# Second attention: values as the stationary operand of the weighted sums, attention weights divided on ScalarE before they are transposed, half of the queries in the last key block

## The edit

The weighted sums swap their operands: the values are now the stationary side and the transposed weights of four heads stream past them (512 columns), so a block takes 3 matmuls where it took 12, and the result comes out already transposed. `turn_back` and `weighed` are gone. The division moves ahead of the transposes: ScalarE multiplies each head's `E` by its inverse sum in place (`divide`, 4 a group), and `spread` waits for `s_en`, set by it, where it waited for `s_e`. The copy of key block 2 moves from ScalarE to VectorE. In key block 3 only the later 64 queries of each head are copied, subtracted and multiplied, since the mask leaves no weight there for the others. The last group's sums are made in two halves of two heads, in two banks, and each half goes through its output weights by itself. The pieces of ScalarE and VectorE are put in another order.

```diff
-        ON = sb("ON", [P, REP1, HD1])
...
+        LATE = slice(P // 2, P)
+        shown = lambda r, k: four(r) if k < NKT - 1 else four(r)[:, :, LATE]
+
+        last = lambda s: bank[(6, 3)[s]][:, 0:2 * P]
         turned = lambda u, k: bank[(4, 5, 4, 5)[k] if u < KV1 - 1 else (4, 5, 1, 2)[k]]
...
+                def divide(u, h):
+                    act.wait_ge(s_sum, 2 * u + h // 2 + 1)
+                    act.activation(E[:, u % 2, h, :], E[:, u % 2, h, :], ACT.Copy, scale=rs[:, u % 2, h:h + 1]).then_inc(s_en, 1)
+
                 def high(u, k):
                     i = NKT * u + k
                     act.wait_ge(s_kT, i + 1)
                     if i >= 4:
                         act.wait_ge(s_pv, i - 3)
-                    act.activation(PTs[:, i % 4, 0, :], turned(u, k)[:, :], ACT.Copy).then_inc(s_phi, 1)
+                    act.activation(shown(PTs[:, i % 4, 0, :], k), shown(turned(u, k)[:, :], k), ACT.Copy).then_inc(s_phi, 1)
...
                 exps(1, 0)
                 exps(1, 1)
-                def turned_out(u):
-                    act.wait_ge(s_oT, u + 1)
-                    act.activation(OT[:, 0, REP1 * u:REP1 * u + REP1, :], four(bank[6][:, :]), ACT.Copy).then_inc(s_ohi, 1)
+                for h in range(REP1):
+                    divide(0, h)
+
+                def turned_out(u, h, n, src):
+                    act.activation(OT[:, 0, REP1 * u + h:REP1 * u + h + n, :], src.rearrange("p (h n) -> p h n", h=n), ACT.Copy).then_inc(s_ohi, 1)
 
                 for u in range(KV1):
+                    if u >= 1:
+                        act.wait_ge(s_pv, NKT * u)
+                        turned_out(u - 1, 0, REP1, bank[6][:, :])
                     high(u, 0)
-                    if u >= 1:
-                        turned_out(u - 1)
-                    for k in range(1, NKT):
-                        high(u, k)
+                    high(u, 1)
                     if u + 1 < KV1:
+                        divide(u + 1, 0)
+                        divide(u + 1, 1)
                         exps(u + 1, 2)
                         exps(u + 1, 3)
+                    high(u, 3)
                     if u + 2 < KV1:
                         exps(u + 2, 0)
                         exps(u + 2, 1)
-                turned_out(KV1 - 1)
+                    if u + 1 < KV1:
+                        divide(u + 1, 2)
+                        divide(u + 1, 3)
+                for s in range(2):
+                    act.wait_ge(s_pv, NKT * (KV1 - 1) + s + 1)
+                    turned_out(KV1 - 1, 2 * s, 2, last(s))
                 bring_table(p, act, ACT.Sqrt)
...
+                def high(u, k):
+                    i = NKT * u + k
+                    v.wait_ge(s_kT, i + 1)
+                    if i >= 4:
+                        v.wait_ge(s_pv, i - 3)
+                    v.tensor_copy(PTs[:, i % 4, 0, :], turned(u, k)[:, :]).then_inc(s_phv, 1)
+
                 def low(u, k):
                     i = NKT * u + k
-                    v.wait_ge(s_phi, i + 1)
-                    v.tensor_tensor(PTs[:, i % 4, 1, :], turned(u, k)[:, :], PTs[:, i % 4, 0, :], ALU.subtract).then_inc(s_plo, 1)
...
-                def attended(u):
-                    v.wait_ge(s_ohi, u + 1)
-                    hd = slice(REP1 * u, REP1 * u + REP1)
-                    v.tensor_tensor(OT[:, 1, hd, :], four(bank[6][:, :]), OT[:, 0, hd, :], ALU.subtract).then_inc(s_olo, 1)
+                def attended(u, h, n, src, done):
+                    v.wait_ge(s_ohi, done)
+                    hd = slice(REP1 * u + h, REP1 * u + h + n)
+                    v.tensor_tensor(OT[:, 1, hd, :], src.rearrange("p (h n) -> p h n", h=n), OT[:, 0, hd, :], ALU.subtract).then_inc(s_olo, 1)
...
-                def weighed(u):
-                    v.wait_ge(s_pv, NKT * (u + 1))
-                    v.tensor_tensor(ON[:, :, :], four(bank[6][:, :]), rs[:, u % 2, :].rearrange("p (h o) -> p h o", o=1).broadcast_to([P, REP1, HD1]),
-                                    ALU.mult).then_inc(s_on, 1)
-
                 for u in range(KV1):
+                    if u >= 1:
+                        attended(u - 1, 0, REP1, bank[6][:, :], u)
                     low(u, 0)
-                    if u >= 1:
-                        attended(u - 1)
+                    if u + 1 < KV1:
+                        inverse(u + 1, 0)
                     low(u, 1)
                     if u + 1 < KV1:
                         peak(u + 1, 2)
                         peak(u + 1, 3)
                         shift(u + 1, 1)
-                        inverse(u + 1, 0)
+                    high(u, 2)
                     low(u, 2)
-                    low(u, 3)
                     if u + 2 < KV1:
                         peak(u + 2, 0)
+                        peak(u + 2, 1)
+                        shift(u + 2, 0)
+                    low(u, 3)
                     if u + 1 < KV1:
                         inverse(u + 1, 1)
-                    if u + 2 < KV1:
-                        peak(u + 2, 1)
-                        shift(u + 2, 0)
-                    weighed(u)
-                attended(KV1 - 1)
+                for s in range(2):
+                    attended(KV1 - 1, 2 * s, 2, last(s), KV1 + s)
                 v.wait_ge(s_y, 1)
...
-                        pe.wait_ge(s_e, REP1 * (u + 1))
+                        pe.wait_ge(s_en, REP1 * (u + 1))
...
+                def weigh(u, k, out, h, n):
+                    own = slice(0, P) if k < NKT - 1 else LATE
+                    dst = out.rearrange("p (h n) -> p h n", h=n)[:, :, own]
+                    for i, (x, y) in enumerate(TERMS):
+                        mm = pe.matmul(dst, half(p.V[:, k, u * HD1:(u + 1) * HD1, :], y), four(PTs[:, (NKT * u + k) % 4, x, :])[:, h:h + n, own],
+                                       start=(k == 0 and i == 0), stop=(k == NKT - 1 and i == 2))
+                    return mm
+
                 def product(u, k):
-                    i = NKT * u + k
                     if k == 0 and u >= 1:
                         pe.wait_ge(s_olo, u)
-                    pe.wait_ge(s_plo, i + 1)
+                    pe.wait_ge(s_plo, NKT * u + k + 1)
                     if u == 0 and k == 0:
                         pe.wait_ge(p.ctx_sems["vlo"], TB)
                         pe.wait_ge(s_xq, 1)
-                    for h in range(REP1):
-                        for n, (x, y) in enumerate(TERMS):
-                            mm = pe.matmul(bank[6][:, h * P:(h + 1) * P], PTs[:, i % 4, x, h * P:(h + 1) * P], half(p.V[:, k, u * HD1:(u + 1) * HD1, :], y),
-                                           start=(k == 0 and h == 0 and n == 0), stop=(k == NKT - 1 and h == REP1 - 1 and n == 2))
-                    mm.then_inc(s_pv, 1)
-
-                def turn_back(u):
-                    pe.wait_ge(s_on, u + 1)
-                    for h in range(REP1):
-                        mm = pe.transpose(bank[6][:, h * P:(h + 1) * P], ON[:, h, :], p.identf[:, :])
-                    mm.then_inc(s_oT, 1)
-
-                def output(u):
-                    pe.wait_ge(s_olo, u + 1)
+                    weigh(u, k, bank[6][:, :], 0, REP1).then_inc(s_pv, 1)
+
+                def output(u, heads=range(REP1)):
+                    pe.wait_ge(s_olo, u + 1 + heads[0] // 2)
                     if u == 0:
                         pe.wait_ge(p.split_done, p.HAVE["WO"])
                         pe.wait_ge(s_xq, 2)
                         pe.wait_ge(p.loaded["sel"], 16)
                         for t in range(TB):
                             pe.matmul(bank[7][:, 0:D], p.sel[:, t, :], p.X[:, t, :], start=(t == 0), stop=False)
-                    for h in range(REP1 * u, REP1 * u + REP1):
+                    for h in [REP1 * u + h for h in heads]:
...
                     spread(u, 0)
-                    if u >= 1:
-                        turn_back(u - 1)
                     spread(u, 1)
...
-                spread(KV1 - 1, 0)
-                turn_back(KV1 - 2)
-                for k in range(1, NKT):
+                for k in range(NKT):
                     spread(KV1 - 1, k)
                 output(KV1 - 2)
-                for k in range(NKT):
-                    product(KV1 - 1, k)
-                turn_back(KV1 - 1)
-                output(KV1 - 1)
+                pe.wait_ge(s_e, H1)
+                pe.wait_ge(s_plo, NKT * KV1)
+                for s in range(2):
+                    for k in range(NKT):
+                        mm = weigh(KV1 - 1, k, last(s), 2 * s, 2)
+                    mm.then_inc(s_pv, 1)
+                for s in range(2):
+                    output(KV1 - 1, range(2 * s, 2 * s + 2))
```

(17 more changed lines are left out.)

## The computation

```python
# x: (4, 256, 256); 16 query heads, 4 key/value heads (4 query heads share one), head size 128
q, k, v = heads(x @ wq), heads(x @ wk), heads(x @ wv)     # q and k: RMS-normed, then rotary positions
k_full = repeat(concat([k_ctx, k]), 4)                    # 256 context keys, then 256 tokens
v_full = repeat(concat([v_ctx, v]), 4)
mask = concat([zeros(256, 256), causal(256, 256)])        # a token sees itself and earlier tokens
probs = softmax(q @ k_full.T / sqrt(128) + mask)
out = (probs @ v_full).reshape(B, L, 2048) @ wo
x = x + out
```

## The kernel as it stood

| | before |
|---|---|
| time, median of 3 runs | 213.45 us (213.36 to 214.92) |
| the profiled execution's own time | 213.35 us |
| its span (slowest core) | 211.4 us (cores: 203.3 to 211.4) |
| PE busy | 178.8 us, 85% |
| DVE busy | 134.0 us, 63% |
| ACT busy | 98.0 us, 46% |
| mean granted TensorE clock of that core | 0.952 |

### One profiled run, no edit

How to read it: one execution, slowest core, us unless ns; L and a number is a source line. 1 busy time by engine, 2 the same in 40 slices (tenths; PEclk the granted TensorE clock), 3 DMA queues, 4 the chain that set the end, 5 groups by cost and what they waited for, 6 DMA issues and landing times. The chain is left out here.

```text
span 211.4 us, 4057 instructions; the slowest of 8 cores (203.3 to 211.4 us)
## 1 busy us (share of the span) xinstructions
PE 178.8 (85%) x1568; PEld 130.7 (62%) x1568; DVE 134.0 (63%) x312; ACT 98.0 (46%) x203; POOL 104.7 (50%) x137
## 2 busy tenths in 40 slices
PE   6798920797996799779999988999957999999994
PEld 2476710464553576339984566878754889888872
DVE  7678720285675839875987586846724761856663
ACT  2574940274474253533548557565524374322310
POOL 8819880086599025321089999999953000000000
PEclk9999995599799589999999999999999999999999
DMA  4699869799700000039995000000000000000000
GB/s 133 115 260 262 302 152 251 229 329 317 307 7 0 0 3 0 0 85 344 342 379 172 0 0 3 0 3 0 2 3 0 0 3 3 0 0 5 0 0 25
DMA packets 12291, 21.33 MB, mean 101 GB/s; under 512 B 1808, under 2 KB 8081, under 8 KB 12017
## 3 DMA queue, kind: packets, MB, share of 16 engines
q1 hardware_dynamic: 11043, 20.20, 30.3%
q10 hardware_dynamic: 942, 0.79, 1.8%
q0 software_dynamic: 288, 0.10, 0.4%
HBM read 20.85 MB, written 0.33 MB: 100 GB/s over the span
## 5 line engine op out<-in xcount | busy, mean ns | idle before, releaser
L507 DVE TENSOR_REDUCE NM<-pair 128x2 bf16<-128x512 f32 (+1 forms) x24 | 16.1, 687 | 17.1 <-PE pair L647 13.3
L445 ACT ACTIVATE PT<-pair 128x512 f32<-128x512 f32 x24 | 12.8, 603 | 16.2 <-PE pair L671 15.9
L1712 PE MATMUL d<-zm,WB 128*128 128x256 bf16 x168 | 19.3, 273 | 0.3 <-DVE zm L1588 0.3
L1712 PEld LDWEIGHTS d<-zm,WB 128*128 128x128 bf16 x168 | 16.3, 98 | 2.3 <-issue 0.5
L924 POOL TENSOR_TENSOR kv_room<-kv_room 128x512 bf16<-128x512 f32 x6 | 6.6, 1119 | 19.5 <-DVE kv_room L1200 9.2
L924 POOL TENSOR_TENSOR WO<-WO 128x512 bf16<-128x512 f32 x8 | 9.8, 1251 | 9.8 <-DVE hqT L845 9.8
L1128 ACT ACTIVATE E<-c,bias,rq 128x512 f32<-128x512 f32 x16 | 12.3, 774 | 4.9 <-DVE bias L1215 4.9
L924 POOL TENSOR_TENSOR WB<-WB 128x448 bf16<-128x448 f32 x16 | 14.3, 942 | 0.0
L1224 DVE TENSOR_TENSOR ropeT<-c,ropeT 128x512 bf16<-128x512 f32 x16 | 10.7, 685 | 5.6 <-ACT ropeT L1136 5.6
L1371 PE MATMUL c<-kv_room,ropeT 128*128 128x128 bf16 x192 | 13.0, 218 | 1.3 <-DVE ropeT L1224 1.2
L924 POOL TENSOR_TENSOR WQ<-WQ 128x512 bf16<-128x512 f32 x8 | 8.0, 1044 | 11.9 <-DMA WQ<-WQ_in 11.9
(11 more groups left out here) (296 smaller groups left out, 466.5 us busy)
## 6 DMA issues: line engine op xcount, KB each, us to landing
WB<-WB_in SPq DMA_DIRECT2D x1, 3584.0 KB, 15.5
WQ<-WQ_in SPq DMA_DIRECT2D x1, 2048.0 KB, 15.8
WO<-WO_in SPq DMA_DIRECT2D x1, 2048.0 KB, 14.4
WG<-WG_in SPq DMA_DIRECT2D x1, 1792.0 KB, 18.2
WDA<-WDA_in SPq DMA_DIRECT2D x1, 1792.0 KB, 21.8
raw<-w12T_in SPq DMA_DIRECT2D x1, 1408.0 KB, 9.4
WA<-WA_in SPq DMA_DIRECT2D x1, 1024.0 KB, 8.3
WD<-WD_in SPq DMA_DIRECT2D x1, 896.0 KB, 17.7
```

What stands on the lines that cost most here:

```text
L445: act.activation(exps(g)[:, i, :], bank[i][:, :], ACT.Exp).then_inc(s_e, 1)
L507: v.tensor_reduce(out, src, AX.X, ALU.max, negate=True).then_inc(s_fa, 1)
L1712: mm = pe.matmul(lora(m, w), half(p.WB[:, w, t, m * P:(m + 1) * P, :], x), zm[:, y, w, t, :], start=(i == 0), stop=(i == 3 * ET1 - 1))
```

## Timing with the edit

New time over old: 1.0202, so slower.

The changed kernel takes 218.24 us (median of 4 runs, 217.06 to 219.62) beside 214.19 us of the kernel before in the same comparison (213.36 to 215.36): 1.0202 times, 95% interval 1.0146 to 1.0258. It is slower by 4.05 us.

What follows compares the result with a forecast made beforehand. TensorE was taken as nearly gapless through groups 0 to 2, the last group as a bare chain of latencies. 213.45 + 1.0 (attention's late end) + 1.4 (clock) = 215.8 us, range 212.4 to 218.6.

Steps and rivals of the forecast that it cites:

- the clock's term: After TensorE's 4.5 us idle stretch its clock falls for some microseconds, costing about 1.4 us on the chain of scores.
- group 0's transposes start: Group 0's transposes wait for group 1's exponentials and four divides, until about 123.9 instead of 119.35; TensorE idles some 4.5 us.
- group 0's round, first transposes to group 1's: The round after group 0's first transposes, a chain over three engines up to group 1's transposes, was put at 10.5 us.
- group 1's transposes start late by: Group 1's transposes start near 134.2 where they started at 128.09, 6.1 us late.
- the last group's start late by: Savings in groups 1 and 2, from weighted sums and around the transposes back, cut the 6.1 us delay to about 4.0 us.
- saved in the last group: In the last group, no division before the first copy, shorter sums, overlapping halves and less ScalarE work save 3.0 us.
- the end late by: After the last group's saving, the end of the attention is 1.0 us late.
- The chain of divides, scores, maxima and exponentials: After group 0's late transposes, three engines run scores, maxima, exponentials of groups 1 and 2, then the last divides: 10.5 us.
- Why the round is long: Group 1's transposes await the last divides, which come only after group 2's exponentials; round put at 10.5 us.
- The way to end not slower: Clock holds and ScalarE's divides slip into waits it has anyway, so the last group's saving outweighs the late start: 212.5 us.

## Afterwards

### Why the prediction was right, and which term of it was too small

The prediction was slower, at 215.8 us (1.1%), in a range of 212.4 to 218.6 us. Measured was 218.24 us, 1.0202 times before, 4.05 us slower where 2.4 us had been forecast: the direction and the mechanism held, and the clock's term was too small. That the time still lies in the range is partly chance, as the balance below shows.

**The main cause.** Sixteen divides of 713 ns each stand on ScalarE ahead of the transposes and leave TensorE without work twice, for 4.5 us before group 0 and, with 0.5 us of matmuls in between, for most of 3.3 us before group 1; TensorE's clock falls to 1.2 GHz in the first gap on all eight cores and in the second on three of them. With filler matmuls in both gaps, which leaves the transposes waiting for the divides as before and keeps the clock at 2.4 GHz, the kernel took 1.0016 times before (0.9964 to 1.0069). With no divides at all, the weights left undivided, it took 208.4 us beside 213.7 before. So the divides make the loss; their delay is nearly made up by what the change saves elsewhere, and what is left is the clock.

Point by point, counted from the first exponential of group 1 (before, it was 40.15 us from there to the attention's result; this is the stretch spoken of below). The right column is the kernel with both gaps filled, where only the order of work counts:

| step | predicted | measured, gaps filled |
|---|---|---|
| group 0's transposes start | 3.95 us | 4.13 us |
| group 0's round, first transposes to group 1's | 10.3 us (134.2 - 123.9; the prediction says 10.5 us, 0.2 us more than its own times give) | 10.33 us |
| group 1's transposes start late by | 6.1 us | 6.3 us |
| the last group's start late by | 4.0 us | 4.3 us |
| saved in the last group | 3.0 us | 2.94 us (11.70 to 8.76) |
| the end late by | 1.0 us | 1.4 us |

- *The chain of divides, scores, maxima and exponentials*: right, and the sum of savings against it too. One reason that it was a little short is the divide: 0.64 us apart, four in 2.55 us, where about 0.6 us each had been assumed.
- *Why the round is long*: said as "only then the last divides, which group 1's transposes await". With these two divides ahead of the two exponentials, all 16 still made, the stretch fell from 43.2 to 40.6 us, both on cores whose clock fell once for 3.4 us. It was their place. (The kernel took 0.989 times before, 0.9796 to 0.9984, though its stretch was still 0.2 to 0.5 us longer than before.)
- *The clock, "worth about 1.4 us"*: this is the term that was too small. It had been sized for one fall. One fall of 3.4 us cost the stretch 1.3 to 1.6 us (43.0 to 43.2 instead of 41.55, and 42.9 to 43.2 when only the second gap was left), one of 6.8 us cost 2.3 us. But there are two gaps. On three of eight cores the clock fell in both, the two rounds took 2.4 and 2.8 us longer, and the stretch 46.7 us: 5.2 us for the clock. The kernel's time is that of its slowest core, and those three were the slowest: 216.4, 216.0 and 214.9 us, with the next at 213.4 us. That group 1's transposes wait for the last divides was in the reasoning; that TensorE stands nearly idle meanwhile and its clock can fall again was not, and got no price.
- The Trainium skill, "TensorE: Matmul & The Clock Gate", section "HAM oscillation — how this bites in real kernels", describes the pattern: a loop that waits in each turn pays for the fall of the clock again in each turn. This case's trace agrees on three of eight cores, with two falls in two rounds, and with none once the waits were filled; on the other five the second wait brought no second fall.
- *The way to end not slower*, that the clock holds and the divides slip into waits, at 212.5 us: the first half is what the filled kernel shows, 213.5 us, level with before; the second half did not happen as the kernel stands, and did for the two divides of each group that were moved.

In the profiled executions the balance closes: the slowest core's stretch, from that exponential to the attention's result, is 46.76 instead of 40.16 us, 6.6 us longer, of which 1.4 us is order of work and 5.2 us clock; it had entered the stretch 1.5 us earlier than the slowest core of before (118.42 against 119.95), and the span grew by 5.0 us. This is the chance in the number: with two falls on a core that starts as late as the slowest of before, the span would be 119.95 + 46.76 + 51.25 = 218.0 us, and the time, 2.0 us above the span as in the profiled execution, about 220 us, an estimate beyond the range's end of 218.6 us. One of the four executions, at 219.62 us, was beyond it. Why some cores with a long first fall lose the clock again and core 3, with nearly the same first fall, does not, stays open. How much of the 4.05 us each fall makes alone isn't settled by times either: with one gap filled the kernel took 1.0124 or 1.016 times before, with intervals that reach from 0.4% to 2.6%.

### What to carry to other kernels

Work moved off the busiest engine onto an idle one is not free when it lands ahead of something that the busy engine waits for: count the new chain, and look where in the other engine's order the new work stands, since the same 16 instructions cost the stretch 2.6 us less when two of each group ran in a wait that was there anyway. For each gap that a change opens in TensorE's work, add the price of a fallen clock as a term of its own, once for each gap, and take it for the unluckiest of all cores: here three of eight paid twice, and they set the time. A few filler matmuls in a known gap are a cheap test of how much of a loss is clock.

### What the runs showed of the hardware that was not expected

- The clock fell in the second gap although the longest idle piece in it was 1.9 us: TensorE was busy 0.50 us and 0.75 us in two windows of 2 us. In the changed kernel it fell there on three cores of eight; with the first gap filled, or without its four divides, it fell there on all eight.
- The price of a fall is not fixed. On the same kernel one fall with the clock at 0.50 for 3.4 us cost 1.5 us, one of 6.8 us cost 2.3 us, two of 6.8 us each cost 5.2 us; the second of them cost 2.84 us (5.99 instead of 3.15 us from the first to the third block's transposes of group 1), while the same gap alone, with a fall of 3.4 us, cost 1.3 to 1.6 us.
- ScalarE's copy with a scale from SBUF to SBUF took 713 ns for 128x512 in fp32, and its plain copy from PSUM to SBUF, written as bf16, 600 ns. The two differ in the source, in the type written and in the scale, which is read from a tile, and no run here tells which of these makes the difference.
